# Relative scores of the second attention added by an identity product in PSUM instead of by GpSimd

**Profiler page.** One profiled execution on the slowest core, in us unless ns is written; L12 is line 12 of the kernel. 1 busy time (PEld: TensorE's weight loads), 2 busy tenths in 40 slices (PEclk: granted clock), 3 DMA queues, 4 the chain that ended last, 5 costly groups with the idle time before them and its releaser, 6 DMA issues. The chain is left out here.

```text
span 3690.4 us, 65967 instructions
## 1 busy us (share of the span) xinstructions
PE 2871.5 (78%) x18104; PEld 1909.1 (52%) x18104; DVE 3327.5 (90%) x14013; ACT 1886.3 (51%) x6025; POOL 1974.3 (53%) x3174
## 2 busy tenths in 40 slices
PE   2668878888888888788887888887878878865575
PEld 2445555555555555555555555555555555543223
DVE  6689999999999999999999999999999999999122
ACT  1246565656555555655565656555565656543100
POOL 1336565666665565656566565656565655655100
PEclk9588989888989998898889899998999898987667
DMA  6022322232322232232323232232323232334499
GB/s 205 38 89 78 101 87 86 90 97 81 98 86 84 89 95 86 87 101 81 95 82 97 84 95 85 89 100 81 95 87 92 84 94 80 97 125 129 139 389 318
DMA packets 362023, 396.18 MB, mean 107 GB/s; under 512 B 88851, under 2 KB 350518, under 8 KB 359734
## 3 DMA queue, kind: packets, MB, share of 16 engines
q1 hardware_dynamic: 357046, 387.78, 33.1%
q10 hardware_dynamic: 4608, 4.20, 0.3%
HBM read 202.62 MB, written 189.27 MB: 106 GB/s over the span
## 5 line engine op out<-in xcount | busy, mean ns | idle before, releaser
L1757 DVE MAX8 top<-shared 128x8 f32<-128x256 f32 x3456 | 1287.1, 413 | 0.0
L1765 DVE MATCH_REPLACE8 shared<-top,shared 128x256 f32<-128x256 f32 x3072 | 1233.5, 409 | 0.0
L1392 ACT ACTIVATE shared<-bank 128x512 f32<-128x512 f32 (+2 forms) x800 | 382.9, 487 | 459.5 <-PE bank L1302 160.6
L1320 PE MATMUL bank<-shared 128*64 128x256 f32 x3072 | 481.4, 440 | 56.5 <-ACT shared L1392 48.2
L966 POOL TENSOR_TENSOR scores<-scores,rel_in 128x512 f32<-128x512 f32 x256 | 325.7, 1273 | 330.3 <-ACT scores L1392 320.8
L974 POOL TENSOR_SCALAR shared<-scores,top 128x256 f32<-128x256 f32 x256 | 293.4, 1146 | 259.0 <-DVE top L1755 245.2
L992 POOL TENSOR_SCALAR shared<-shared,rsum 128x256 f32<-128x256 f32 x512 | 250.7, 502 | 249.7 <-DVE rsum L1779 222.3
L1320 PEld LDWEIGHTS bank<-shared 128*64 128x64 f32 x3072 | 211.8, 152 | 248.6 <-issue 136.2
L984 POOL TENSOR_SCALAR spare<-spare,rsum 128x128 f32<-128x128 f32 (+1 forms) x512 | 226.9, 462 | 209.4 <-DVE rsum L1659 209.3
L1278 PE MATMUL bank<-xnT,wqk 128*128 128x256 f32 x1024 | 298.7, 444 | 26.1 <-ACT xnT L1392 26.1
L1533 ACT ACTIVATE shared<-scores,nmax 128x256 f32<-128x256 f32 x512 | 242.7, 502 | 71.5 <-POOL nmax L946 65.0
(11 more groups left out here) (213 smaller groups left out, 6605.0 us busy)
## 6 DMA issues: line engine op xcount, KB each, us to landing
rel_scr<-rel_sb SPq DMA_DIRECT2D x256, 383.0 KB, 2.5
rel_in<-rel_scr SPq DMA_DIRECT2D x256, 256.0 KB, 3.0
att_scr<-shared SPq DMA_DIRECT2D x256, 256.0 KB, 2.1
shared<-att_scr SPq DMA_DIRECT2D x256, 127.0 KB, 2.2
spare<-in_w SPq DMA_DIRECT2D x18, 1024.0 KB, 13.8
w<-in_w SPq DMA_DIRECT2D x18, 1024.0 KB, 12.6
fc<-in_w SPq DMA_DIRECT2D x14, 1024.0 KB, 13.6
wqk<-in_w SPq DMA_DIRECT2D x7, 1024.0 KB, 14.1
```

Source lines behind the costliest of these rows:

```text
L1320: ins = pe.matmul(outs[i], v, probsT1[:, i, kc, :], start=(kc == 0), stop=(k > 0 and kc == NT - 1))
L1392: act.activation(dst, src, ACT.Copy, **kw).then_inc(done, 1)
L1757: last[t] = ch.step(dve.max(top[:, h % 2, t, r, :], src))
L1765: last[t] = ch.step(dve.match_replace(work[:, t, :], top[:, h % 2, t, r, :], src, NEG))
```

**Old kernel.**

| | us |
|---|---|
| time, median of 3 | 3697.45 (3693.98 to 3706.24) |
| profiled execution, its own time | 3692.49 |
| span of its profile | 3690.4 |
| TensorE busy | 2871.5 (78%) |
| VectorE busy | 3327.5 (90%) |
| ScalarE busy | 1886.3 (51%) |
| GpSimd busy | 1974.3 (53%) |

**Task.**

```python
q, k, v = (to_heads(q), to_heads(k), to_heads(v))        # 16 heads of 64, 256 tokens
scores = jnp.einsum('bhid,bhjd->bhij', q, k) * SCALE
coords = jnp.arange(n)
dist = jnp.clip(coords[:, None] - coords[None, :], -MAXREL, MAXREL) + MAXREL
rel_k = rel_k_emb[dist]
scores = scores + jnp.einsum('bhid,ijd->bhij', q, rel_k)
top_vals = jax.lax.top_k(scores, TOPK)[0]                # TOPK = 64
threshold = top_vals[..., -1:]
scores = jnp.where(scores < threshold, -jnp.inf, scores)
attn = jax.nn.softmax(scores, axis=-1)
```

**Modification.** The relative scores are added to the scores while these are in PSUM: after the two products of a tile, which now leave their accumulation open, two products of the identity matrix with `rel_in` close it. TensorE waits for the read of `rel_in` ahead of the first product of a pair. `rel_add` and its three places in the order of GpSimd are gone, and ScalarE's copy out of PSUM signals `s1_ready` itself.

```diff
--- before.py
+++ after.py
@@ -560,7 +560,6 @@
         rel_out = [bsem(f"rel_written{i}") for i in range(2)]
         rel_back = [bsem(f"rel_read{i}") for i in range(2)]
         s1_ps = bsem("scores1_in_psum")
-        s1_left = bsem("scores1_left_psum")
         s1_ready = bsem("scores1_ready")
         max1_ready = bsem("rowmax1_ready")
         e1_ready = bsem("exp1_ready")
@@ -958,13 +957,6 @@
                                 upper[:, 0:m].unsqueeze(1).to_broadcast([P, 2, m]), ALU.mult)
                         ins.then_inc(low_ready, 1)
 
-                    def rel_add(f):
-
-                        pool.wait_ge(s1_left, n.f(f))
-                        pool.wait_ge(rel_back[f % 2], 16 * n.j(f // 2))
-                        s = flat(scores[:, f % SLOTS])
-                        pool.tensor_tensor(s, s, flat(rel_in[:, f % 2]), ALU.add).then_inc(s1_ready, 1)
-
                     def cut(h):
 
                         pool.wait_ge(limit_ready, h // 2 + 1)
@@ -1042,16 +1034,8 @@
                                     scale0(k - 3)
                                     scale0(k - 2)
                             if h % 2 and p == 4 * h + 2:
-                                for j in n.makes(h):
-                                    rel_add(2 * j)
                                 if now is not None:
                                     scale(h - 1)
-                                if h == H1 - 1:
-                                    for j in n.makes(h):
-                                        rel_add(2 * j + 1)
-                            if h % 2 == 0 and p == 4 * h:
-                                for j in n.makes(h - 1):
-                                    rel_add(2 * j + 1)
                             if old is not None and p == ADD1:
                                 norm_end()
                             if old is not None and p == GATES:
@@ -1253,18 +1237,23 @@
                     def front(j):
 
                         pe.wait_ge(rel_ready, n.f(2 * j + 1))
+                        for i in range(2):
+                            pe.wait_ge(rel_back[i], 16 * n.j(j))
                         for t in range(NT):
                             for i in range(2):
                                 at = slice(D1 * i, D1 * (i + 1))
-                                ins = pe.matmul(bank[1 + i][:, t * T:(t + 1) * T],
-                                                qkT1[at, j % 2, 0, t * P:(t + 1) * P],
-                                                qkT1[at, j % 2, 1, :], start=True, stop=True)
+                                pe.matmul(bank[1 + i][:, t * T:(t + 1) * T],
+                                          qkT1[at, j % 2, 0, t * P:(t + 1) * P],
+                                          qkT1[at, j % 2, 1, :], start=True, stop=False)
+                            for i in range(2):
+                                ins = pe.matmul(bank[1 + i][:, t * T:(t + 1) * T], ident[:, :], rel_in[:, i, t, :],
+                                                start=False, stop=True)
                         ins.then_inc(s1_ps, 1)
 
                     def qk1(j):
 
                         if j > n.j0:
-                            pe.wait_ge(s1_left, n.f(2 * j - 1))
+                            pe.wait_ge(s1_ready, n.f(2 * j - 1))
                         if j == 1:
                             pe.wait_ge(xnT_moved, 1)
                         src = xnT1
@@ -1505,7 +1494,7 @@
                         if f >= SLOTS and now is not None and f % 2:
 
                             act.wait_ge(p1_ready, (f - SLOTS) // 2 + 1)
-                        leave(flat(scores[:, f % SLOTS]), bank[1 + f % 2][:, :], s1_left)
+                        leave(flat(scores[:, f % SLOTS]), bank[1 + f % 2][:, :], s1_ready)
 
                     def qk_out(j):
                         act.wait_ge(qk1_ps, n.j(j))
```

**After the run.** Run time went up by 8.1%.

The changed kernel takes 3997.47 us (3987.11 to 4001.95) against 3696.75 us: 1.081 times the time of the kernel before, 95% interval 1.0785 to 1.0834. It is about 300 us slower.

What follows compares the result with a forecast made beforehand. The prediction took VectorE to bound the loop over the images. From 3697 us it added 11 us for late first-attention scores and subtracted 5 us for the removed GpSimd additions: about 3703 us, range 3682 to 3750 us.

Steps and rivals of the forecast that it cites:

- VectorE bounds the loop: Loop over the images: VectorE is the bound, busy 206.2 us of a 211 us turn and idle 4.8 us.
- The stretch of 211 us: The profile stretch of the loop over the images that the prediction took as one turn long.
- The products, 2.3 us for each pair, 19 us a turn: Four added TensorE products of 256 columns per pair of heads, sized from the q and k products: 8 x 2.3 us.
- The wait, judged small from one pair: TensorE's wait for the relative scores' read ahead of a pair's products: about 1 us more where the gap is small.
- 36 us of idle time a turn on TensorE is room: The added 19 us a turn fit TensorE's idle time, leaving it under VectorE at about 193 of 211 us.
- The margin of 1.6 us ahead of the first attention's scores: Scores finish 1.6 us before VectorE reads them; 2.3 us of added work exceeds this by 0.7 us; 11 us lost.
- The strongest adverse case, 3753 us: All five odd heads of each turn make VectorE wait 0.7 us for first-attention scores: 56 us lost, giving 3753 us.
- The GpSimd additions, credited with 5 us: Removing 256 GpSimd additions, 325.7 us off VectorE's path, returns at most 77 us; credited about 5 us.

**Why the prediction was wrong.**

The prediction forecast 3703 us, at most 3750; the kernel took 3997.5 us.

**The main cause.** The changed kernel is 300 us slower because TensorE, which runs in program order, stands idle 199 us for the DMA read of the relative scores, on top of the work of the identity products; together the two use up the room that TensorE had beside VectorE. Without the GpSimd additions the kernel took 3670.7 us; with the products put in alone 3748.7 us, with the wait alone 3726.2 us, with both 3997.5 us. The separate prices add up to 133 us, the pair costs 327 us. With the same products and the same wait one point later in TensorE's order, and ScalarE's copies of the scores one point later too, the time was 3792.9 us.

**That VectorE bounds the loop: right before, no longer after.** The prediction had VectorE as the bound throughout; it was busy 206.2 of 211 us before. After the change it is busy 202.2 of 229 us, and most of its waits end on TensorE's work or on ScalarE's behind it. Putting ScalarE's exponential ahead of its copies of the scores removed the largest of these waits but only 56 us of time: the waits moved mostly to other places that TensorE feeds. The stretch of 211 us that the prediction calls one turn is a little more than one, as a turn takes 202 us; its busy and idle times of a turn shrink by about a twentieth, and no step changes.

**The products, 2.3 us for each pair, 19 us a turn: the right size at the full clock, too small in the changed kernel.** The rows of one pair on TensorE's timeline, of the kernel with the scores one point later:

```profile
1105.27 0.70 PE L1245 MATMUL bank<-qkT 64*128 64x256 f32 x4
1105.90 1.13 PE L1249 MATMUL bank<-rel_in,ident 128*128 128x256 f32 x4
1106.96 0.70 PE L1245 MATMUL bank<-qkT 64*128 64x256 f32 x4
1107.59 1.13 PE L1249 MATMUL bank<-rel_in,ident 128*128 128x256 f32 x4
```

From 1105.27 to 1108.72 us is 3.45 us, where the q-k products alone took 1.13 us in the kernel before: 2.3 us more, as predicted. In the changed kernel the mean over 118 pairs is 4.4 us and the slowest take 6.4 us; with the products and no wait the mean is 3.7 us. The identity products alone were busy 369.0 us, 2.9 us a pair, in the changed kernel, and 309.9 us, 2.4 us a pair, without the wait. The granted clock in three stretches of the changed kernel (columns: busy us of PE, PEld, DVE, ACT and POOL, then the clock, the DMA share and GB/s):

```profile
1529.00:1534.40 5.40, 2.71 (x18) 1.72 (x15) 5.40 (x24) 4.45 (x10) 0.90 (x2) 1.00 0.60 186
1534.40:1537.00 2.60, 2.59 (x8) 1.48 (x8) 2.31 (x10) 0.00 (x0) 0.93 (x2) 0.61 0.16 56
...
1563.50:1567.00 3.50, 3.43 (x18) 2.03 (x18) 3.50 (x17) 0.13 (x2) 2.19 (x6) 1.00 0.00 0
```

TensorE was busy only 2.71 of the 5.4 us ahead of the pair at 1534.4 us, and part of its idle time was the wait for the read; behind it the granted clock averages 0.61, between the two levels 0.5 (1.2 GHz) and 1.0 (2.4 GHz). At the pair of 1563.5 us it was 1.00, though TensorE had stood 1.34 us for the read there too. One record of an identity product takes 379 ns at the least and 796 ns at the most. The Trainium skill, "TensorE: Matmul & The Clock Gate", section "Part 1: The HAM clock gate", says that the clock has these two levels and follows how busy the engine has lately been; the trace agrees, with 796 against 379 ns. TensorE is busy 3158.1 us in the changed kernel and 3070.7 us with the same number of products and no wait, so 87 us are the same work done more slowly. That is a part of the 249 us between these two kernels; the rest is idle time of TensorE (839.2 against 674.7 us). What the lower clock costs without the waiting was not isolated.

**The wait, judged small from one pair: the first step that failed.** The prediction showed a pair whose read had been issued 6.7 us ahead of the products, allowed about 1 us where the gap is small, and left the wait out of its sum. Another pair of the same trace of the kernel before, 21 us later:

```profile
1536.89 2.38 SPq L789 DMA_DIRECT2D rel_in<-rel_scr  x2
...
1537.47 1.13 PE L1259 MATMUL bank<-qkT 64*128 64x256 f32 x8
```

The second of its two reads was issued at the end of this stretch, about 1539.27 - 0.36 = 1538.9 us, and a read lands 2.6 us after its issue at the earliest, so at 1541.5 us; the products had started at 1537.47 us, 4 us sooner. By this estimate the read landed after the start of the products in 66 of the 117 pairs between 430 and 3386 us. So the wait could be read off before: the old order hid the read behind the products and ScalarE's copy, and only GpSimd needed it. Put into the kernel before by itself, the wait stopped TensorE 84 times, for 173 us in total, and the time rose by 95 us.

**That 36 us of idle time a turn on TensorE is room: the second step that failed.** The prediction compared busy time alone, 193 of 211 us, and saw the engine stay under VectorE. But most of TensorE's idle time is its own waiting, and most of it stays when work is added. From 430 to 3386 us of the kernel before it idled 550 us, of which 274 us were for ScalarE, 85 us for GpSimd and 64 us for a DMA. With the additions on GpSimd gone and nothing else changed it idled 803.0 us of 3667.1; with the products and no wait it still idled 674.7 us of 3745.4, and the time was 78 us longer. How much room was left shows in the wait. Without the products TensorE stood 182 us for the read, but its idle time rose by only 13 us, from 803.0 to 816.2 us: the wait took the place of other waits. Beside the products it stood 199 us and its idle time rose by 165 us, from 674.7 to 839.2 us. Over the kernel before, TensorE's busy time rose by 286.6 us and its idle time by 20.3 us; together these are the 306.9 us by which the profiled span grew.

**The margin of 1.6 us ahead of the first attention's scores: about right for the products alone, and a small part of the price.** The prediction let a fifth of about five odd heads a turn lose 0.7 us each. With the products and no wait for the read, VectorE waited there 17 times for 14.3 us (430 to 3430 us), near the predicted 16 times and 11 us. But three other waits were as long or longer: 23.6 us for SyncE's release of the next turn, 21.2 us for the exponential of the gate logits on ScalarE and 18.4 us ahead of the selection, and the time was 78 us above the kernel without additions. With the wait for the read as well it waited there 37 times for 31.2 us, since a stop of up to 5.9 us exceeds the margin by itself, and 199.7 us ahead of the selection, a place that the prediction does not name. The strongest adverse case, 3753 us, came near the time with the products alone (3748.7 us) by another way than the one it counted.

**The GpSimd additions, credited with 5 us: too low.** Taking them away gave 3670.7 against 3700.8 us, 30 us, and VectorE's wait for an exponential on ScalarE fell from 29.8 to 4.9 us. The gain is real, and what replaced the additions outweighs it. Why the exponential comes earlier is open.

**What to carry to other kernels.**

When an engine takes over an operand that another engine used to wait for, look in the trace at when that operand arrives against the start of its new consumer, for all instances and not for one: here the transfer was late in over half of them, and an engine that works in order passes its stop on to what is queued behind. Count an engine's room as its idle time less the waits that will stay, and price added work and an added wait together, since each uses the room of the other. If the operand has to be waited for, put the consumer where the engine has other work meanwhile: one point later, with the copies that follow moved too, gave back 205 of 300 us.

**What the runs showed of the hardware.**

A wait on TensorE came with slower products around it. With 199 us of waiting for the read the 1024 records of identity products took 494 ns on average, and the mean granted clock of the execution was 0.881; with the products one point later and 52 us of waiting it was 435 ns and 0.897; with no wait, and zeros as data, 428 ns and 0.900.

The price of a wait was not its length. Standing 182 us for the read cost the kernel 55 us where TensorE had no identity products, and standing 199 us cost it 249 us where it had them.
